# A GRU step with its three gates in separate PSUM banks, and its weights loaded first

### Which function is being tuned?

```python
def cell(h, x):
    gi = x @ W_ih + b_ih          # (32, 768)
    gh = h @ W_hh + b_hh
    i_r, i_z, i_n = split(gi, 3);  h_r, h_z, h_n = split(gh, 3)
    r = sigmoid(i_r + h_r)
    z = sigmoid(i_z + h_z)
    n = tanh(i_n + r * h_n)
    return (1.0 - z) * n + z * h
hs = scan(cell, h0, x)            # 32 steps
q, k, v = hs @ Wq.T, hs @ Wk.T, hs @ Wv.T
x = x + attention(rope(q), rope(k), v) @ Wo.T + bo
x = x + ffn(conv(x))
```

### What was edited?

The reset gate gets its own bank, `ps_s` 0, the update gate `ps_s` 1; the candidate stays in `ps_o`. The state products go in the order reset, candidate, update, each of 64 columns. The input products of update come after the previous step's `fresh`, right ahead of the state products. `project_chunk` moves from the end of a step to a place between the step's input products and the update gate's. A few VectorE and ScalarE results move between PSUM and SBUF, and some waits move. The DMAs of `w_ih` and `w_hh` are issued first; those of h0 and the first x go to ScalarE's queue; everything else waits for `w_hh`. WARM, the number of opening products on zeros, goes from 24 to 16.

```diff
-WARM = 24
+WARM = 16
...
+        gate_r, gate_z, update = ps_s[:, 0, 0:CW], ps_s[:, 1, 0:CW], ps_s[:, 1, CW:2 * CW]
...
         def _(sp):
-            sp.dma_start(state[:, :], h0).then_inc(h0_loaded, 16)
-            sp.dma_start(xT[:, :, 0:X_FIRST, :], x_t[:, :, 0:X_FIRST, :]).then_inc(x_first_loaded, 16)
             sp.dma_start(wih, w_ih).then_inc(wih_loaded, 16)
             sp.dma_start(whh, w_hh).then_inc(whh_loaded, 16)
+            sp.wait_ge(whh_loaded, 16)
...
-            def gru_step(t, u, first=False):
-                pe.matmul(ps_o[:, u, 0:3 * CW], ones16[:, :], bias16[:, 0:3 * CW], start=True, ...)
-                pe.matmul(ps_s[:, u, 0:CW], ones16[:, :], bias16[:, 3 * CW:4 * CW], start=True, ...)
-                pe.wait_ge(x_ready, t + 1)
-                for bank, cols, w_cols in ((ps_o, slice(0, 2 * CW), slice(0, 2 * CW)), (ps_s, slice(0, CW), slice(2 * CW, 3 * CW))):
-                    ... x_now products ...
-                mm.then_inc(x_projected, 1)
-                pe.wait_ge(state_ready, t + 1)
-                for bank, cols, w_cols, ready in ((ps_o, slice(CW, 3 * CW), slice(0, 2 * CW), reset_gates),
-                                                  (ps_s, slice(0, CW), slice(2 * CW, 3 * CW), update_gates)):
-                    ... stateT products ...
-                    mm.then_inc(ready, 1)
+            def gru_inputs(t, u, first=False):
+                if not first:
+                    pe.wait_ge(reset_ready, t)
+                pe.matmul(gate_r, ones16[:, :], bias16[:, CW:2 * CW], start=True, stop=False, skip_group_check=True)
+                pe.matmul(gate_n(u), ones16[:, :], bias_n, start=True, stop=False, skip_group_check=True)
+                pe.wait_ge(x_ready, t + 1)
+                add_input(ps_s[:, 0, :], slice(0, CW), slice(CW, 2 * CW), u)
+                add_input(ps_o[:, u, :], slice(0, CW), slice(0, CW), u)
+
+            def gru_state(t, u, first=False):
+                if not first:
+                    pe.wait_ge(fresh_ready, t)
+                pe.matmul(gate_z, ones16[:, :], bias16[:, 3 * CW:4 * CW], start=True, stop=False, skip_group_check=True)
+                add_input(ps_s[:, 1, :], slice(0, CW), slice(2 * CW, 3 * CW), u).then_inc(x_projected, 1)
+                pe.wait_ge(state_ready, t + 1)
+                add_state(ps_s[:, 0, :], slice(0, CW), slice(0, CW), u).then_inc(reset_gates, 1)
+                add_state(ps_o[:, u, :], slice(CW, 2 * CW), slice(CW, 2 * CW), u).then_inc(cand_gates, 1)
+                add_state(ps_s[:, 1, :], slice(0, CW), slice(2 * CW, 3 * CW), u).then_inc(update_gates, 1)
...
-            with pe.Fori(0, A_HALF - 1) as i:
+            with pe.Fori(0, A_HALF - 2) as i:
                 for u in range(2):
-                    gru_step(i * 2 + (STEPS // 2 + u), u)
+                    gru_inputs(i * 2 + (STEPS // 2 + u), u)
                     project_chunk(i, u)
-            for u in range(2):
-                gru_step(STEPS - 2 + u, u)
+                    gru_state(i * 2 + (STEPS // 2 + u), u)
+            for t in range(STEPS - 4, STEPS):
+                gru_inputs(t, t % 2)
+                if STEPS - 3 <= t <= STEPS - 2:
+                    project_chunk(A_HALF - 2, t - (STEPS - 3))
+                gru_state(t, t % 2)
+            pe.wait_ge(reset_ready, STEPS)
...
         def _(act):
+            act.dma_start(state[:, :], h0).then_inc(h0_loaded, 16)
+            act.dma_start(xT[:, :, 0:X_FIRST, :], x_t[:, :, 0:X_FIRST, :]).then_inc(x_first_loaded, 16)
             act.dma_start(bias_raw[:, :, :], gate_bias).then_inc(bias_loaded, 16)
...
-                    nc.scalar.activation(cand[:, 1, :], ps_o[:, u, 3 * CW:4 * CW], ACT.Tanh, ...).then_inc(cand_ready, 1)
-                    act.wait_ge(hs_saved, t + 2)
+                    nc.scalar.activation(cand[:, 1, :], cand[:, 0, :], ACT.Tanh, ...).then_inc(cand_ready, 1)
                     act.wait_ge(x_projected, t + 1)
+                    act.wait_ge(hs_saved, 2)
...
+                    dve.wait_ge(cand_gates, t + 1)
                     dve.wait_ge(reset_ready, t + 1)
...
+                    dve.wait_ge(hs_saved, t + 1)
+                    dve.wait_ge(kept_ready, t + 1)
                     dve.wait_ge(cand_ready, t + 1)
                     ... fresh ...
-                    dve.wait_ge(kept_ready, t + 1)
                     dve.wait_ge(fresh_ready, t + 1)
                     ... state, then the transpose ...
```

More of the change, by code:

```diff
@@ L201, in v_w, with gate_n @@
             return w[:, V_AT + k * VW:V_AT + (k + 1) * VW]
+        gate_r, gate_z, update = ps_s[:, 0, 0:CW], ps_s[:, 1, 0:CW], ps_s[:, 1, CW:2 * CW]
+        bias_n = bias16[:, :].rearrange("p (a n c) -> p a n c", a=2, n=2)[:, :, 0, :]
+        def gate_n(u):
+            return ps_o[:, u, 0:2 * CW].rearrange("p (a c) -> p a c", a=2)
         def scores(half):
@@ L229, in block_kernel @@
         reset_gates = sem("reset_gates")
+        cand_gates = sem("cand_gates")
         update_gates = sem("update_gates")
@@ L355, in three, with add_input @@
                 return pe.matmul(ps, a_hi, b_hi, start=False, stop=last)
-            def gru_step(t, u, first=False):
-                pe.matmul(ps_o[:, u, 0:3 * CW], ones16[:, :], bias16[:, 0:3 * CW], start=True, stop=False, skip_group_check=True)
-                pe.matmul(ps_s[:, u, 0:CW], ones16[:, :], bias16[:, 3 * CW:4 * CW], start=True, stop=False, skip_group_check=True)
-                pe.wait_ge(x_ready, t + 1)
-                for bank, cols, w_cols in ((ps_o, slice(0, 2 * CW), slice(0, 2 * CW)), (ps_s, slice(0, CW), slice(2 * CW, 3 * CW))):
[L363 to L366, removed]
-                mm.then_inc(x_projected, 1)
+            def add_input(bank, cols, w_cols, u):
+                for k in range(KC):
+                    for c in range(CB):
+                        mm = pe.matmul(bank[BATCH * c:BATCH * (c + 1), cols], x_now[:, u, k, :], wih[:, k, c, w_cols],
+                                       start=False, stop=False, skip_group_check=True)
+                return mm
@@ new lines, in add_state @@
+            def add_state(bank, cols, w_cols, u):
+                for k in range(KC):
+                    for c in range(CB):
+                        mm = pe.matmul(bank[BATCH * c:BATCH * (c + 1), cols], stateT[:, 1 - u, k, :], whh[:, k, c, w_cols],
+                                       start=False, stop=(k == KC - 1), skip_group_check=True)
+                return mm
+            def gru_inputs(t, u, first=False):
[3 more added lines that the diff above has]
+                pe.matmul(gate_n(u), ones16[:, :], bias_n, start=True, stop=False, skip_group_check=True)
+                pe.wait_ge(x_ready, t + 1)
+                add_input(ps_s[:, 0, :], slice(0, CW), slice(CW, 2 * CW), u)
+                add_input(ps_o[:, u, :], slice(0, CW), slice(0, CW), u)
@@ L401, in _ @@
             pe.wait_ge(wih_loaded, 16)
-            gru_step(0, 0, first=True)
-            gru_step(1, 1)
+            gru_inputs(0, 0, first=True)
+            gru_state(0, 0, first=True)
+            gru_inputs(1, 1)
+            gru_state(1, 1)
             with pe.Fori(1, A_HALF) as i:
                 for u in range(2):
-                    gru_step(i * 2 + u, u)
+                    gru_inputs(i * 2 + u, u)
+                    gru_state(i * 2 + u, u)
             pe.wait_ge(w_split, -(-QK_COLS // SPLIT_STEP))
-            with pe.Fori(0, A_HALF - 1) as i:
+            with pe.Fori(0, A_HALF - 2) as i:
                 for u in range(2):
-                    gru_step(i * 2 + (STEPS // 2 + u), u)
+                    gru_inputs(i * 2 + (STEPS // 2 + u), u)
                     project_chunk(i, u)
-            for u in range(2):
-                gru_step(STEPS - 2 + u, u)
+                    gru_state(i * 2 + (STEPS // 2 + u), u)
[5 more added lines that the diff above has]
+            pe.wait_ge(reset_ready, STEPS)
             keep_clock(KEEP, ps_s[:, 0, :])
@@ L637, in gru_steps @@
                     act.wait_ge(reset_gates, t + 1)
-                    nc.scalar.activation(reset[:, :], ps_o[:, u, CW:2 * CW], ACT.Tanh, scale=0.5 / STATE_SCALE).then_inc(reset_ready, 1)
+                    nc.scalar.activation(reset[:, :], gate_r, ACT.Tanh, scale=0.5 / STATE_SCALE).then_inc(reset_ready, 1)
                     act.wait_ge(update_gates, t + 1)
-                    nc.scalar.activation(ps_s[:, u, CW:2 * CW], ps_s[:, u, 0:CW], ACT.Tanh, scale=0.5 / STATE_SCALE).then_inc(update_ready, 1)
+                    nc.scalar.activation(update, gate_z, ACT.Tanh, scale=0.5 / STATE_SCALE).then_inc(update_ready, 1)
                     act.wait_ge(cand_summed, t + 1)
-                    nc.scalar.activation(cand[:, 1, :], ps_o[:, u, 3 * CW:4 * CW], ACT.Tanh, scale=1.0 / STATE_SCALE).then_inc(cand_ready, 1)
-                    act.wait_ge(hs_saved, t + 2)
+                    nc.scalar.activation(cand[:, 1, :], cand[:, 0, :], ACT.Tanh, scale=1.0 / STATE_SCALE).then_inc(cand_ready, 1)
```

(17 more changed lines are left out.)

### What did one profiled run look like?

How to read it: one execution, slowest core, us unless ns; L and a number is a source line. 1 busy time by engine, 2 the same in 40 slices (tenths; PEclk the granted TensorE clock), 3 DMA queues, 4 the chain that set the end, 5 groups by cost and what they waited for, 6 DMA issues and landing times.

```text
span 426.0 us, 14035 instructions
## 1 busy us (share of the span) xinstructions
PE 378.4 (89%) x5664; PEld 272.6 (64%) x5664; DVE 331.9 (78%) x690; ACT 211.1 (50%) x377; POOL 234.4 (55%) x185
## 2 busy tenths in 40 slices
PE   8777788889979999999999999999967259999995
PEld 4555577666545665666666656666654257888884
DVE  2444444448799999999999999999997657888786
ACT  2346666647574372561652725716534545443432
POOL 9435666666999659488598595896960000000000
PEclk9999999999999999999999999999998767999999
DMA  8930000020100102002012020010000000000000
GB/s 294 418 125 0 0 2 0 0 71 31 27 27 2 51 0 74 25 0 98 0 32 67 0 74 25 0 49 0 3 0 2 0 2 2 2 26 1 25 25 25
DMA packets 5974, 17.06 MB, mean 40 GB/s; under 512 B 960, under 2 KB 2368, under 8 KB 5568
## 3 DMA queue, kind: packets, MB, share of 16 engines
q1 hardware_dynamic: 5808, 16.49, 11.0%
q10 hardware_dynamic: 144, 0.26, 0.2%
HBM read 15.70 MB, written 1.05 MB: 39 GB/s over the span
## 4 chain that ended last, share of the span: by engine, by line
PE 66%; DVE 19%; ACT 8%; issue 3%; DMA 2%; POOL 0%; SPq 0%; DVEq 0%; POOLq 0%
PE ps_qk L353 9%; PE ps_qk L354 8%; PE ps_qk L355 8%; PE ps_o L478 7%; PE ps_s L462 6%; PE ps_o L376 5%; PE ps_o L353 5%; PE ps_o L355 4%; PE ps_o L354 4%; PE ps_s L353 3%; PE ps_s L354 3%; PE ps_s L355 3%; DVE p_bd L897 2%; ACT hs_hi L751 2%; DVE hs_lo L977 2%
## 5 line engine op out<-in xcount | busy, mean ns | idle before, releaser
L1137 POOL TENSOR_TENSOR arena<-arena 128x1024 f32<-128x1024 f32 x32 | 75.3, 2364 | 42.1 <-DVE arena L864 42.0
L679 ACT COPY k_bd<-arena 32x1024 f32<-32x1024 f32 x64 | 66.8, 1044 | 7.1 <-POOL arena L1137 6.3
L353 PE MATMUL ps_qk<-hs_hi,w_lo 128*128 128x512 f16 (+2 forms) x184 | 53.2, 315 | 0.9 <-POOL hs_lo L1115 0.9
L354 PE MATMUL ps_qk<-hs_lo,w_hi 128*128 128x512 f16 (+2 forms) x184 | 53.0, 314 | 0.0
L355 PE MATMUL ps_qk<-hs_hi,w_hi 128*128 128x512 f16 (+2 forms) x184 | 52.9, 314 | 0.0
L897 DVE STREAM_TRANSPOSE p_bd<-soft 32x512 f32<-32x512 f32 x64 | 44.9, 702 | 1.0
L860 DVE TENSOR_TENSOR arena<-ps_qk,tab 128x1024 f32<-128x1024 f32 x30 | 36.5, 1218 | 6.9 <-PE ps_qk L355 6.9
L478 PE MATMUL ps_o<-p_bd,v_s 128*64 128x128 f32 x512 | 32.9, 284 | 8.1 <-DVE o_lo L908 7.4
L478 PEld LDWEIGHTS ps_o<-p_bd,v_s 128*64 128x64 f32 x512 | 29.1, 142 | 13.0 <-DVE p_bd L897 5.5
L696 ACT COPY v_s<-ps_o 128x512 f32<-128x512 f32 x32 | 18.7, 585 | 36.4 <-PE ps_o L355 36.4
L376 PE MATMUL ps_o<-w_gru,stateT 128*32 128x128 f32 x512 | 20.6, 278 | 17.7 <-DVE stateT L845 17.3
(11 more groups left out here) (139 smaller groups left out, 999.9 us busy)
## 6 DMA issues: line engine op xcount, KB each, us to landing
raw_qk<-w_qk_dram SPq DMA_DIRECT2D x6, 512.0 KB, 3.3
arena<-w_first_dram SPq DMA_DIRECT2D x1, 2520.0 KB, 14.9
arena<-w_first_dram SPq DMA_DIRECT2D x1, 2100.0 KB, 19.4
raw_v<-w_v_dram SPq DMA_DIRECT2D x7, 256.0 KB, 2.6
raw_o<-w_o_dram SPq DMA_DIRECT2D x7, 256.0 KB, 2.7
w_gru<-w_conv_dram SPq DMA_DIRECT2D x1, 1024.0 KB, 4.9
out_dram<-arena SPq DMA_DIRECT2D x4, 256.0 KB, 2.2
w_gru<-w_ih_dram SPq DMA_DIRECT2D x1, 768.0 KB, 5.7
```

What stands on the lines that cost most here:

```text
L353: pe.matmul(ps, a_lo, b_hi, start=first, stop=False)
L354: pe.matmul(ps, a_hi, b_lo, start=False, stop=False)
L679: last = nc.scalar.copy(k_bd[rows, :, half * BH:(half + 1) * BH, h, :], k_s[rows, :, half * BH:(half + 1) * BH, :])
L1137: nc.gpsimd.tensor_tensor(into, both[:, 0], both[:, 1], ALU.add).then_inc(qk_rotated, 1)
```

### How long did it take before?

| | |
|---|---|
| measured, median of 3 | 429.93 us |
| profiled execution, its own time | 427.81 us |
| its span | 426.0 us |
| mean granted TensorE clock | 0.974 |
| TensorE busy / weight loads busy | 378.4 us / 272.6 us |
| VectorE / ScalarE / GpSimd busy | 331.9 / 211.1 / 234.4 us |
| transposes of the state, start of first and last | 11.8 and 93.9 us |

### What was expected?

The prediction took TensorE's work to bound the 14 steps with a projection, at 3.0 us against 2.65. Its terms, 5 - 0.5 - 1.7, made about +3 us: 432.8 us, range 427 to 436.

### Faster or slower?

Slower: a run takes 1.8% more time than it did.

The changed kernel took 436.92 us (median of 4, 436.12 to 438.68) against 429.69 us before (median of 4, 428.22 to 430.23): ratio 1.0179, 95% interval 1.0139 to 1.022, slower by about 7 us. The profiled execution took 437.02 us with a span of 435.2 us, 9.2 us over that of before; of the kernel before a faster execution than its median was profiled (427.81 us), so the profiles lie further apart than the medians. The forecast of slower held; the time lay outside its range, and the traces show that it was slower for other reasons than forecast.

The account below looks back on a forecast made before the run.

Parts of the forecast that it names:

- The forecast of slower: Whole kernel: 432.8 us predicted, with chances slower 0.67, the same 0.09, faster 0.24.
- this term at -1.7 us: Start of the GRU: with both weights issued first, the first state products start about 1.7 us earlier.
- What it said of w_hh: Start of the GRU: the first state products wait for w_hh until 9.50 us; issuing weights first shortens this about 1.7 us.
- this term at nothing: First turn of the loop of steps: no waiting for instructions was counted; added matmuls appear only as TensorE work.
- TensorE's work in a step: Second-half steps with a projection: work rises from 2.10 to about 3.0 us and sets the period, +5 us over 14 steps.
- its strongest rival: GRU steps: 64-column groups issue faster, the chain sets 2.50 us, steps give -4.5, start -1.7, some 424 us; faster 0.24.
- the shorter chain: Latency chain of each GRU step: 0.10 to 0.15 us saved a step; 0 to -1 us over steps without a projection.

### Why it was slower, and why the forecast missed

**The cause.** Two parts of the change cost time. The new loads make TensorE's first state products start 4.7 us later, and the new step makes TensorE stand still for 4.2 us in the first turn of the loop of steps, waiting for its own instructions. The gain, 0.09 us a step, was smaller than either. With the new loads alone the kernel took 433.3 us, 3.6 over the kernel before; with the new step alone 434.5 us, 4.8 over; with both 436.9 us, 7.2 over. The two sums overlap by about 1 us, less than their intervals can resolve.

**The loads: a small transfer was put behind 1.5 MB.** The first bias products need the 256 KB of biases. Before, they were issued first on ScalarE's queue and landed in 3.0 us. The change put h0 and the first x ahead of them, and both weights, issued at the same time on SyncE's queue, beside them: 7.1 us to land. VectorE's first operation on them then took 2.55 us for 0.81, and TensorE started the first state products at 14.22 us for 9.50. With the small loads put back in front, the rest of the new loads as they were and 24 opening products, the changed kernel started them at 9.79 us and took 431.5 us. No run separates the two sides of the new order, the 288 KB ahead of the biases on their queue and the weights beside them. The forecast put this term at -1.7 us, and that is the first step that failed. What it said of w_hh was right to the tenth (it landed at 7.8 us for 9.5); but it took for granted that the biases, which had been ready at 5.5 us, 4 us before the first state products, would stay early, and so the start moved by +4.7 us. The Trainium skill's page "DMA: Bandwidth & Descriptors", section on queues, rings and completion order, says that each DMA engine takes turns between the queues it has work for; the 3.0 and 7.1 us agree with a small transfer that shares the engines with large ones.

**The step: more instructions, fetched while the DMA engines were full.** Split gates need 16 more matmul instructions in the program for each step (48 for 32, the biases apart). In the first turn of the loop TensorE stood still for 1.25 and 2.96 us without any semaphore to wait for that the profile shows, where before it did so for 0.45 us, and the clock went to half behind the long one. Two runs name the two conditions. The kernel before, given 16 idle products a step, showed stalls of 1.3 and 3.6 us and took 436.8 us with an unchanged step of 2.63 us: beside the loads of before, the number of instructions suffices. The changed step with the old loads showed 3.5 and 1.2 us; with 5.8 MB of later weights held back until the fourth step it showed 0.3 us and took 429.6 us instead of 434.5, despite a wait of 3.0 us for those weights. So the stalls need both: code that TensorE goes through for the first time and DMA engines that are busy.

That TensorE waits for the instructions themselves is in the DMA view of the traces, which counts packets of a queue named "instruction" (16 KB each). Read in stretches of 0.1 us, it gives the start of each packet, and a packet stands ahead of every stall at the same distance (us):

| kernel | a packet starts | a stall ends |
|---|---|---|
| before | 13.6 | 16.08 |
| changed | 18.0, 24.0 | 20.32, 26.42 |
| before, 16 more products a step | 13.1, 19.4 | 15.37, 21.85 |
| new step, old loads | 13.6, 19.6 | 16.16, 21.89 |
| the same, later weights held back | 14.0 | 16.32 |

All 19 such stalls that the views of the waits list in the eight traces before 108 us end 2.2 to 2.9 us after the start of such a packet. And the packet comes late when the DMA engines are full: the first one behind 10 us starts at 13.6 us in the new step with the old loads and at 10.4 us with the later weights held back, where TensorE is at the same place (first transposes at 11.51 and 11.60 us). Which engine a packet is for the trace does not say. Two of these views, the new step with the old loads from 13 to 14 us and with the later weights held back from 10 to 11 us (queue: packets, MB, share of 16 engines):

```profile
q1 hardware_dynamic: 17, 0.34, 82.5%
q8 instruction: 1, 0.02, 5.5%
```

```profile
q1 hardware_dynamic: 52, 0.12, 29.5%
q8 instruction: 1, 0.02, 5.5%
```

The Trainium skill, page "Runtime: NRT & Kernel Launch", section on instruction fetch mechanics, says that the sequencer fetches its code through a DMA queue of its own in 16 KiB blocks and that crossing a block is mostly hidden. The first agrees (the page of the profile counts 20 instruction packets, 0.33 MB, on queue 8 after, 16 and 0.26 MB before); the second holds about as long as the DMA engines are quiet (0.3 us), and not beside bulk loads, where a stall reaches 3.6 us. The forecast put this term at nothing without a reason: it counted the longer program only as work in the steady step.

**The half clock follows, it does not lead.** With 44 opening products for 16, and the rest of the change as it was, TensorE had no idle time before the biases, the first transpose came 1.1 us sooner, and the kernel took 438.4 us, no less than without: the stalls then came earlier (2.6 us in step 1, 1.4 us before step 3), and the clock fell again behind them.

**The term of the forecast that was mis-sized: TensorE's work in a step.** The forecast put it at 3.0 us in a step with a projection, 0.9 more than before, and so as the bound, worth +5 us in 14 steps. The groups of 64 columns were priced at 0.36 us, from the run of their weight loads. In the changed kernel the reset, candidate and update groups start at 61.04, 61.28 and 61.51 us: 0.23 us each, half of what 128 columns take (0.46 before), so the split costs no TensorE time. TensorE's work in such a step is about 2.4 us (61.03 to about 63.4), 0.3 more than the 2.1 counted before, and the steps with and without a projection both take 2.54 us: the chain of latencies sets the period. This is the way out that the forecast named as its strongest rival; of the -4.5 us that it gave the steps there, 0.09 us a step came true, -2.8 over 31 steps, and the late start and the stalls outweighed it.

**The term that was about right: the shorter chain.** 0.10 to 0.15 us a step were forecast and 0.09 measured. The reset tanh starts 0.49 us after the state products for 0.71 (61.53 - 61.04; 63.02 - 62.31 before), VectorE's first operation 0.82 for 0.97, but of the 0.22 us gained at the tanh 0.15 are left at VectorE's first operation, 0.16 at the candidate's tanh, 0.03 at `fresh` and 0.09 at the transpose. The loss stands between the candidate's tanh, which itself takes 0.26 for 0.22 us, and `fresh`; which of the moved waits and results takes it was not tested.

### To carry to other kernels

Before large loads are moved to the front, look for the small one that was early: whatever is issued beside or behind them may become what the start waits for. A rise in the instruction count of a loop is paid on the first pass, and much more if bulk loads fill the DMA engines at that moment, so hold loads that are not needed yet until the loop has run once; the steady period tells nothing of it. And price a group of matmuls by the distance from its start to the next group's start, not by the length of its line, which contains the latency of the last one.

### What did the hardware show beyond that?

VectorE's first operation on the biases (128x256, f32 to f16) started at 8.93, 8.63 and 8.61 us in the three kernels with the new loads (as the change has it, new loads alone, 44 opening products) and ended at 11.5 us in all three, 0.14 to 0.15 us after GpSimd's second memset of k_bd (11.33). Before, it started at 3.77 and ended at 4.58, 0.14 us after GpSimd's memset of p_bd (4.44). The operations behind it (two inputs each) took 0.42 to 0.43 us, before the change beside a running memset (at 4.61 us), without such a wait. The Trainium skill, page "SBUF — State Buffer", section on the two separate sides, describes this as an exclusive lock on a port pair that VectorE shares with GpSimd, held for a whole instruction; the four cases agree. Of the 4.7 us of the late start up to 1.7 us (2.55 - 0.81) are this wait. No run moved the memset, so that share was not tested by itself.

Whether the stalls also make the time vary more is not shown: the changed step with the old loads took from 430.65 to 435.96 us in four runs, the kernel before from 427.96 to 432.02 in eighteen.
